# Down projection of a transformer layer as seven half-depth Strassen products with streamed float16 weights

## The chip, the cores and the metric

The kernel runs on the 8 cores of one Trainium2 chip. Each core computes two of the sixteen sequences by itself; no data goes between cores. The metric is the device time of the slowest core in microseconds (us). Tiles of 512 tokens are numbered from 0 to 7 on each core.

## The reference, cut to what is computed

One layer: attention over windows of 128 tokens, each looking at itself and at the window before it, then a gated feed-forward block, each followed by a residual sum and a layer norm.

```python
x = L0_attn_x                                              # 16 x 2048 x 1024
x = _layernorm(x + _L0_attn_ref(x, W_qkv, W_out))          # 16 heads of 64, windows of 128, causal, rotary
...
gate = jnp.einsum('bsd,hd->bsh', x, wg)                    # weights: int32 / 127, hidden size 3072
up = jnp.einsum('bsd,hd->bsh', x, wu)
h = jax.nn.silu(gate) * up
x = _layernorm(x + jnp.einsum('bsh,dh->bsd', h, wd))       # down projection, 3072 -> 1024
```

## The kernel before, in words

A core works through 8 tiles of 512 tokens (t = 0 to 7, four per sequence), software-pipelined across tiles. TensorE (PE) is programmed in one fixed order, and the other engines have programs of their own that meet it at semaphores.

For tile t at least 1, PE's program has three parts. **The attention stage** has eight steps p = 0 to 7. A step does pv (probabilities times values) of the step before, the scores of two units (2p and 2p+1), and one eighth of the down projection of the *previous* tile: `down(prev, p)` is 24 matmuls of 512 columns (24 chunks of 128 of the hidden size), with the token window w = p // 2 as the stationary operand and half of the output columns as the moving one. After p = 3, 5 and 7 the output projection `outp` of windows 0, 1 and 2 follows (16 matmuls). The down projection fills the time in which ScalarE (ACT) takes the exponential of the scores and VectorE (DVE) masks them; `pv` waits for the mask. **A short middle part** has the last window's output projection and the first projections (q, k, v) of the next tile. **The gate/up stage** has 24 steps hc, each with `gate_up(t, hc)` (16 matmuls) and, after 17 of them, one more projection of the next tile (8 matmuls). ACT takes the silu, DVE multiplies (`h_mul`) and writes chunk hc of `h_sb`. Tile 7 has no next tile, so its gate/up stage is bare; after it the down projection of tile 7 runs alone (t = NT in PE's loop), and its last rows end the program.

The down weights `wd` (24 chunks of 128 x 1024, 16 bit) are loaded once during tile 0 and stay. All loads that cast from 32 bit go through the queue of GpSimd (POOL), in one program order written by hand: at the head of an attention stage three gate/up loads (`gu_load`), `xt_load`, the next tile's inputs (`x16_load`, two), and three query/key weights (`qk_load`); later `xt_load` twice, three more `qk_load`; then in the gate/up stage one `gu_load` per step, three steps ahead, with `qk_load` between. SyncE (SP) issues the transposes of attention rows (`turn_attn`) and of y rows (`turn_y`), the rotations for the rotary embedding, and the stores of finished rows (`store`). On DVE `res_2` adds the residual to a finished half window from PSUM banks 6 and 7 and takes its statistics, `final` normalises it; ACT's `rstd_2` lies between.

## Time and profile before

| | |
|---|---|
| median of 3 runs | 1558.6 us (1558.47 to 1558.83) |
| profiled execution, span of the slowest core | 1556.0 us |
| lies around the span (1558.6 - 1556.0) | 2.6 us |
| PE busy | 1524.3 us, 98% of the span, 8888 matmuls |
| DVE, ACT, POOL busy | 40%, 30%, 14% |
| DMA moved | 205.68 MB, mean 132 GB/s |
| chain that ended last | PE 95%, DMA 2%, ACT 1%, DVE 1% |

The span is that of the profiled execution on its slowest core (core 4; all eight lie between 1551.5 and 1556.0 us). In the rows further down a line of the timeline gives start and duration in us, engine, line of the kernel, operation, output and inputs, and how many alike were merged; in brackets stands idle time before it and what ended it. Matmul durations include the pipeline (379 ns each), so the pace of PE is read from one start to the next. The tile beginning at 410.36 us is tile 2; tile 1 begins at 220.50 us.

### The profile page before, as it was taken

The page shows a single profiled execution, that of the slowest core. Times are in us where ns is not written, and L with a number is a line of the kernel's source. Part 1 is how long each engine was busy: PE and PEld are TensorE (multiplying, and loading weights), DVE is VectorE, ACT ScalarE, POOL GpSimd, SP SyncE. Part 2 cuts the span into 40 slices and gives each one's busy share as a digit, 9 for nine tenths or more (in the row PEclk, how much of TensorE's full clock was granted, in tenths as well). Part 3 has the DMA queues.
Part 4 walks back from the last instruction along what each step waited for, and adds up shares of the span by engine and source line. Part 5 has one row for each costly group of instructions (what it writes and reads, how often), then busy time and mean ns, then how long its engine had stood idle before and what let it go on. Part 6 is the DMA issues. An engine that isn't in the chain of part 4 may idle for free.

```text
span 1556.0 us, 24118 instructions; the slowest of 8 cores (1551.5 to 1556.0 us)
## 1 busy us (share of the span) xinstructions
PE 1524.3 (98%) x8888; PEld 725.9 (47%) x8888; DVE 623.9 (40%) x1041; ACT 462.8 (30%) x679; POOL 213.5 (14%) x398
## 2 busy tenths in 40 slices
PE   6899999999999999999999999999999999999998
PEld 2444445444454444544445444454445444455444
DVE  0663127423364323632247322572326623266213
ACT  1542233322333223332233322433224322233110
POOL 7002120011101111011110121101111011100100
PEclk9999999999999999999999999999999999999999
DMA  9998985498856989379883898748987489783911
GB/s 150 203 195 157 159 128 111 87 174 155 141 97 97 173 154 142 79 123 167 151 136 70 144 172 143 122 90 136 173 142 129 86 140 170 123 143 80 166 26 55
DMA packets 126531, 205.68 MB, mean 132 GB/s; under 512 B 56528, under 2 KB 64848, under 8 KB 126416
## 3 DMA queue, kind: packets, MB, share of 16 engines
q0 software_dynamic: 62624, 157.31, 64.4%
q1 hardware_dynamic: 63792, 46.82, 11.9%
q8 instruction: 73, 1.20, 0.3%
q14 instruction: 42, 0.34, 0.1%
HBM read 316.81 MB, written 16.78 MB: 214 GB/s over the span
## 4 chain that ended last, share of the span: by engine, by line
PE 95%; DMA 2%; ACT 1%; DVE 1%; issue 0%; POOL 0%; SPq 0%; DVEq 0%; ACTq 0%; POOLq 0%
PE sc L536 42%; PE dn L421 21%; PE dn L490 7%; PE dn L334 5%; PE pvb L334 5%; PE dn L341 3%; PE pvb L341 2%; PE sc L334 2%; PE sc L382 2%; PE pvb L401 2%; DMA wv<-wv_d 1%; DMA gu<-wgu_d 1%; PE sc L341 1%; DMA rotb<-qraw 0%; ACT wd L666 0%
## 5 line engine op out<-in xcount | busy, mean ns | idle before, releaser
L536 PE MATMUL sc<-y_fm,gu 128*128 128x512 bf16 (+1 forms) x2656 | 585.8, 376 | 1.9 <-DMA gu<-wgu_d 1.5
L536 PEld LDWEIGHTS sc<-y_fm,gu 128*128 128x128 bf16 x2656 | 258.5, 98 | 310.4 <-issue 2.8
L901 DVE TENSOR_TENSOR h_sb<-pt,sc 128x512 bf16<-128x512 bf16 x190 | 130.6, 688 | 622.3 <-PE sc L536 590.0
L421 PE MATMUL dn<-wd,h_sb 128*128 128x512 bf16 x1512 | 337.7, 379 | 0.0
L701 ACT ACTIVATE pt<-sc,consts 128x512 bf16<-128x512 f32 x190 | 130.6, 688 | 321.2 <-PE sc L536 321.1
L421 PEld LDWEIGHTS dn<-wd,h_sb 128*128 128x128 bf16 x1512 | 142.6, 98 | 169.7
L666 ACT ACTIVATE pt<-sc,consts 128x1024 f16<-128x1024 f32 x112 | 129.7, 1201 | 214.9 <-PE sc L382 214.9
L1044 POOL DMA_DIRECT2D gu<-wgu_d x165 | 87.7, 531 | 612.0 <-PE sc L536 571.9
L490 PE MATMUL dn<-wo,attn_fm 128*128 128x512 f16 x496 | 112.1, 379 | 0.0
L862 DVE SCALAR_TENSOR_TENSOR r<-dn,consts,y_tm 128x512 f32<-128x512 f32 x62 | 46.6, 751 | 107.7 <-PE dn L421 107.7
L805 DVE TENSOR_TENSOR pt<-pt,mask 128x1024 f16<-128x1024 f16 x112 | 74.6, 686 | 22.8 <-ACT pt L666 21.3
L1031 POOL DMA_DIRECT2D qk<-wqk_d x96 | 51.3, 538 | 214.4 <-PE sc L334 135.0
L334 PE MATMUL pvb<-x,qk 128*128 128x512 f16 x336 | 79.4, 379 | 0.0
L490 PEld LDWEIGHTS dn<-wo,attn_fm 128*128 128x128 f16 x496 | 48.5, 98 | 58.5 <-issue 1.1
L334 PE MATMUL dn<-x,qk 128*128 128x512 f16 x288 | 68.0, 379 | 0.0
L650 ACT CAST qraw<-pvb 128x512 f16<-128x512 f32 x47 | 27.7, 588 | 113.3 <-PE pvb L334 109.2
L650 ACT CAST qraw<-dn 128x512 f16<-128x512 f32 x46 | 27.0, 586 | 111.6 <-PE dn L334 111.6
L794 DVE TENSOR_TENSOR rotb<-rotb,cs 128x1024 f16<-128x1024 f16 x56 | 38.5, 688 | 43.6 <-DMA rotb<-qraw 43.6
L1025 POOL DMA_DIRECT2D xt<-x_tm x30 | 16.3, 555 | 260.9 <-DVE r L841 260.6
L334 PEld LDWEIGHTS pvb<-x,qk 128*128 128x128 f16 x336 | 32.9, 98 | 39.6
L844 DVE BATCH_NORM_STATS2 st<-r 128x6 f32<-128x512 f16 x64 | 44.4, 694 | 6.6
L382 PE MATMUL sc<-q_sb,k_sb 64*128 64x128 f16 x992 | 40.5, 218 | 5.3 <-DVE q_sb L796 5.3
(167 smaller groups left out, 1160.4 us busy)
## 6 DMA issues: line engine op xcount, KB each, us to landing
gu<-wgu_d POOLq DMA_DIRECT2D x165, 512.0 KB, 6.8
qk<-wqk_d POOLq DMA_DIRECT2D x96, 256.0 KB, 7.4
out_tm<-r SPq DMA_DIRECT2D x31, 512.0 KB, 3.5
rotb<-qraw SPq DMA_DIRECT2D x224, 64.0 KB, 5.6
xt<-x_tm POOLq DMA_DIRECT2D x30, 256.0 KB, 6.1
x<-x_fm POOLq DMA_DIRECT2D x14, 512.0 KB, 13.0
wd<-wgu_d POOLq DMA_DIRECT2D x12, 512.0 KB, 70.3
wd<-wd_d POOLq DMA_DIRECT2D x24, 256.0 KB, 10.8
```

Source lines behind the costliest of these rows:

```text
L334: mm = e.matmul(out=dst, lhsT=wt[:, dc * 128:(dc + 1) * 128], rhs=x_of(t, dc), start=(dc == 0), stop=(dc == DC - 1))
L341: mm = e.matmul(out=dst, lhsT=x_of(t, dc)[:, w * 128:(w + 1) * 128], rhs=wv[:, dc * 1024 + half * 512:dc * 1024 + (half + 1) * 512], start ...
L382: mm = e.matmul(out=sc[:, o0:o0 + 128], lhsT=k_sb[sub * 64:sub * 64 + 64, k0:k0 + 128], rhs=q_sb[sub * 64:sub * 64 + 64, q0:q0 + 128], sta ...
L421: mm = e.matmul(out=bank(D_BANK[p]), lhsT=h_sb[:, hc * TILE + w * 128:hc * TILE + (w + 1) * 128], rhs=wd[:, hc * 1024 + half * 512:hc * 10 ...
L490: mm = e.matmul(out=bank(o_bank(t, w, half)), lhsT=attn_fm[:, f * 128:(f + 1) * 128], rhs=wo[:, f * 1024 + half * 512:f * 1024 + (half + 1 ...
L536: mm = e.matmul(out=bank(b0 + part)[:, w0 * 128:w1 * 128], lhsT=wt[:, part * 1024 + dc * 128:part * 1024 + (dc + 1) * 128], rhs=y_fm[:, dc ...
L650: e.copy(out=raw_of(t, j)[:, (i % 2) * 512:(i % 2 + 1) * 512], in_=src).then_inc(G["qk_ev"], 1)
L666: e.activation(out=pt_of(t, u), in_=sc[:, sb0:sb0 + 1024], func=AF.Exp, bias=consts[:, 0:1], scale=consts[:, 5:6]).then_inc(G["exp"], 1)
L701: e.activation(out=a_sb[hc % 2], in_=bank(gu_bank(t, hc)), func=AF.Silu, scale=consts[:, 1:2]).then_inc(G["silu"], 1)
L805: e.tensor_tensor(out=p3, in0=p3, in1=maskb, op=ALU.min).then_inc(G["mask"], 1)
L901: e.tensor_tensor(out=h_sb[:, hc * TILE:(hc + 1) * TILE], in0=a_sb[hc % 2], in1=bank(gu_bank(t, hc) + 1), op=ALU.mult).then_inc(G["h"], 1)
L1044: e.dma_start(out=gu[r % 3][:], in_=wgu_d[n % HC]).then_inc(gu_ld[r % 3], 16)
```

## The change

The down projection of tile 0 stays as it was. From tile 1 on it is done by the seven products of Strassen's method in Winograd's form, applied once: tokens are split into two halves of 256, the hidden size into two halves of 1536 (12 chunks), the output columns into two halves of 512. A product is done whole for the token group g = 0 (128 tokens, 12 matmuls of 512 columns) and then for g = 1, so it is 24 matmuls, and a tile has 7 x 24 = 168 in place of 8 x 24 = 192.

- **Weights.** Besides three raw blocks of `wd` the method needs four differences of blocks. In tile 1 nine raw pieces are stored to device memory (`raw_stores`), DVE makes the differences in place (`weight_comb`, 12), and twelve more pieces are stored (`comb_stores`, four each after gate/up steps 5, 9 and 13). A piece is 512 KB; a product takes three. From then on the weights of every product are loaded again for every tile (`dw_load`, 21 a tile) into a ring of six places in the room of `wd`: that is two products. A place is free when both token groups have used it (`d_part`, `d_mm`).
- **Sums of h.** DVE makes two sums and a difference per pair of chunks during the second half of the gate/up stage (`h_sums`), and one large difference (`h_sum_4`) in step p = 2.
- **Sums of products.** Products 0, 1 and 2 accumulate in PSUM banks 6 and 7; after each, ACT copies both groups to SBUF (`down_copy`, 6 a tile) and POOL adds the residual (`add_y`, 8 adds a tile of 128x512). DVE adds the other four products (`down_sum`, 8 a tile). Statistics (`row_stats`) and `final` of all four windows move to the head of the next gate/up stage, and the stores with them.
- **Steps.** Product k runs in step p = k for k below 6; product 6 is split over p = 6 and 7. In tile 7 products 0 to 5 run in the steps and product 6 after the last pv. After the last gate/up stage the seven products of tile 7 run in another order with more PSUM banks.
- All 16-bit data become float16, and `h_mul` also applies the scale of the down weights.

```diff
-                    d_bank_free(t, p)
-                    down(prev, p, 0, HC)
+                        if p < 6:
+                            down_product(prev, p, 0)
+                            down_product(prev, p, 1)
+                        elif t < NT - 1:
+                            down_product(prev, 6, p - 6)
...
+            def down_product(t, k, g):
+                which = d_order(t)[k]
+                for part in range(D_PARTS):
+                    n = D_UNITS * (t - 1) + D_PARTS * k + part
+                    e.wait_ge(dw_ld[n % D_RING], 16 * (n // D_RING + 1))
+                    if part == 0:
+                        down_ready(t, k, g)
+                    for j in range(4):
+                        mm = e.matmul(out=bank(down_bank(t, which, g)), lhsT=h_of(which, 4 * part + j, g),
+                                      rhs=dw_home[n % D_RING][:, j * 512:(j + 1) * 512],
...
+                    if part == D_PARTS - 1:
+                        mm.then_inc(G["d_mm"], 1)
+                    elif g == 1:
+                        mm.then_inc(G["d_part"], 1)
...
+            def dw_load(t, u):
+                n = D_UNITS * (t - 1) + u
...
+                    if part < D_PARTS - 1:
+                        e.wait_ge(G["d_part"], 14 * (tb - 1) + 2 * k + part + 1)
+                    else:
+                        e.wait_ge(G["d_mm"], d_base(tb) + 2 * k + 2)
+                which, part = d_order(t)[u // D_PARTS], u % D_PARTS
+                e.dma_start(out=dw_home[n % D_RING], in_=wstr_d[which, part]).then_inc(dw_ld[n % D_RING], 16)
...
+            def down_feed(t, k):
+                for part in range(D_PARTS):
+                    dw_load(t, D_RING + D_PARTS * k + part)
+                if k < 3:
+                    add_y(t, k, 0)
+                    add_y(t, k, 1)
...
                     x16_load(t + 1, 1)
                     for i in range(3):
                         qk_load(t + 1, i)
+                if t == 1:
+                    raw_stores()
+                else:
+                    for k in range(4):
+                        down_feed(t - 1, k)
                 xt_load(4 * t + 2)
+                if t > 1:
+                    down_feed(t - 1, 4)
...
                     gu_load(24 * t + hc + 3)
+                    if t == 1 and hc in (5, 9, 13):
+                        comb_stores((hc - 5) // 4)
+                    if hc >= HC - 3 - D_RING:
+                        dw_load(t, hc - (HC - 3 - D_RING))
...
+                    if t > 1 and p < 3:
+                        down_copy(t - 1, p, 0)
+                        down_copy(t - 1, p, 1)
...
+                if t > 1:
+                    rstd_rows(t - 1, 0, WPT)
                 for hc in range(HC):
                     silu(t, hc)
...
+                    if t > 1 and 3 <= p < 6:
+                        down_sum(t - 1, p, 0)
+                        down_sum(t - 1, p, 1)
...
-            last_rows()
+            h_sum_4(NT - 1)
+            end_rows()
```

On POOL at the head of tile 2's attention stage there stands before (xt: tokens for the residual, x: inputs of the next tile, qk and gu: weights):

```order
L1044 DMA gu<-wgu_d 128x2048 [waits s_u_mm] x3
L1025 DMA xt<-x_tm 128x1024 [waits s_s_mm,s_r1]
L1011 DMA x<-x_fm 128x4x512 x2
L1031 DMA qk<-wqk_d 128x1024 [waits s_qk_mm] x3
L1025 DMA xt<-x_tm 128x1024 [waits s_r1] x2
L1031 DMA qk<-wqk_d 128x1024 [waits s_qk_mm] x3
```

and after the change (wd from wstr_d: one piece of down weights into its ring place):

```order
L1232 DMA gu<-wgu_d 128x2048 [waits s_u_mm] x3
L1213 DMA xt<-x_tm 128x1024 [waits s_s_mm,s_r1]
L1199 DMA x<-x_fm 128x4x512 x2
L1219 DMA qk<-wqk_d 128x1024 [waits s_qk_mm] x3
L1280 DMA wd<-wstr_d 128x2048 [waits s_d_part] x2
L1280 DMA wd<-wstr_d 128x2048 [waits s_d_mm]
L1292 TENSOR_TENSOR r_0<-wd,y_tm 128x512 [waits s_d_cp,s_out_st0,s_out_st2]
L1292 TENSOR_TENSOR r_1<-wd,y_tm 128x512 [waits s_d_cp,s_out_st1,s_out_st3]
```

The pieces for product 2 are issued behind the next tile's two input loads and three query/key weights, on the same queue; the additions of the residual stand behind them, before the next product's loads.

On PE in step p = 2 of tile 2 there stands before (pvb: attention output, sc: scores, dn: down projection):

```order
L401 MATMUL pvb<-vhat,pt 128x65 [waits s_mask]
L401 MATMUL pvb<-vhat,pt 128x65 x15
L382 MATMUL sc<-q_sb,k_sb 128x128 x16
L421 MATMUL dn<-wd,h_sb 128x512 [waits s_r2]
L421 MATMUL dn<-wd,h_sb 128x512 x23
```

and after:

```order
L451 MATMUL pvb<-vhat,pt 128x65 [waits s_mask]
L451 MATMUL pvb<-vhat,pt 128x65 x15
L432 MATMUL sc<-q_sb,k_sb 128x128 x16
L508 MATMUL dn<-wd,h_sb 128x512 [waits s_dw_ld0,s_d_cp]
L508 MATMUL dn<-wd,h_sb 128x512 x3
L508 MATMUL dn<-wd,h_sb 128x512 [waits s_dw_ld1]
L508 MATMUL dn<-wd,h_sb 128x512 x3
```

The step has 24 matmuls of this kind as before (the last sixteen are not shown), but every four of them now wait for a piece of weights that a DMA brings during the stage.

## Rows read from the trace of the kernel before

**Rows 1.** The page: busy time, share and instructions of each engine.

```profile
PE 1524.3 (98%) x8888; PEld 725.9 (47%) x8888; DVE 623.9 (40%) x1041; ACT 462.8 (30%) x679; POOL 213.5 (14%) x398
```

**Rows 2.** Timeline of PE, tile 2's attention stage: steps 0, 1, 2 and 7.

```profile
410.36 0.40 PE L382 MATMUL sc<-q_sb,k_sb 64*128 64x128 f16 x8
...
417.45 5.35 PE L421 MATMUL dn<-wd,h_sb 128*128 128x512 bf16 x24
422.64 0.65 PE L401 MATMUL pvb<-vhat,pt 128*128 128x65 f16 x16
...
423.78 5.35 PE L421 MATMUL dn<-wd,h_sb 128*128 128x512 bf16 x24
...
461.76 0.62 PE L382 MATMUL sc<-q_sb,k_sb 64*128 64x128 f16 x16
462.32 5.35 PE L421 MATMUL dn<-wd,h_sb 128*128 128x512 bf16 x24
467.51 3.62 PE L490 MATMUL dn<-wo,attn_fm 128*128 128x512 f16 x16
```

**Rows 3.** Timeline of POOL's queue at the head of the same stage.

```profile
411.53 0.53 POOL L1025 DMA_DIRECT2D xt<-x_tm  x1
412.05 1.51 POOL L1011 DMA_DIRECT2D x<-x_fm  x2
413.54 1.64 POOL L1031 DMA_DIRECT2D qk<-wqk_d  x3
```

**Rows 4.** DMAs issued from 411.6 to 416: count, KB each, us from issue to landing.

```profile
x<-x_fm POOLq DMA_DIRECT2D x2, 512.0 KB, 12.8
qk<-wqk_d POOLq DMA_DIRECT2D x3, 256.0 KB, 17.0
xt<-x_tm POOLq DMA_DIRECT2D x1, 256.0 KB, 7.7
```

**Rows 5.** Stages: start:end, length, busy PE, PEld, DVE, ACT, POOL, PEclk, DMA share, GB/s.

```profile
410.40:433.00 22.60, 22.60 (x199) 11.69 (x199) 12.40 (x22) 11.07 (x11) 4.17 (x7) 1.00 1.00 154
31.00:115.00 84.00, 76.09 (x576) 38.73 (x577) 52.81 (x94) 45.12 (x66) 1.60 (x3) 0.98 1.08 197
298.00:410.40 112.40, 112.40 (x523) 50.83 (x523) 29.18 (x44) 28.35 (x43) 18.05 (x34) 1.00 0.88 151
520.00:560.00 40.00, 40.00 (x187) 18.12 (x186) 12.34 (x19) 9.02 (x14) 7.43 (x14) 1.00 1.04 178
```

**Rows 6.** DMAs issued from 443.5 to 446: a store with no other load in flight.

```profile
out_tm<-r SPq DMA_DIRECT2D x1, 512.0 KB, 3.0
```

**Rows 7.** Stages (columns as in rows 5) around PE's idle time in tile 0.

```profile
72.00:75.20 3.20, 0.00 (x0) 0.00 (x0) 2.89 (x5) 0.65 (x2) 0.00 (x0) 0.94 1.08 161
75.20:76.80 1.60, 1.55 (x27) 1.39 (x28) 0.00 (x0) 1.06 (x2) 0.00 (x0) 0.50 1.12 166
76.80:78.90 2.10, 2.10 (x12) 0.91 (x10) 1.62 (x4) 0.82 (x1) 0.00 (x0) 0.66 1.09 157
```

**Rows 8.** Timeline of ACT, tile 2, step 7: the exponentials of two units.

```profile
462.26 2.30 ACT L666 ACTIVATE pt<-sc,consts 128x1024 f16<-128x1024 f32 x2 [2.88 <-PE sc L382]
```

**Rows 9.** Timeline of DVE, tile 2, step 7: the masks of the same units.

```profile
463.89 1.47 DVE L805 TENSOR_TENSOR pt<-pt,mask 128x1024 f16<-128x1024 f16 x2
```

**Rows 10.** Timeline of all engines: the end of the program.

```profile
1546.52 2.78 PE L432 MATMUL sc<-wd,h_sb 128*128 128x256 bf16 x24
...
1549.41 0.48 DVE L883 SCALAR_TENSOR_TENSOR r<-sc,consts,y_tm 128x256 f32<-128x256 f32 x1 [1.60 <-PE sc L432]
...
1551.96 1.00 DVE L894 TENSOR_SCALAR r<-r,ag,rs 128x512 f32<-128x512 f32 x2 [1.17 <-ACT rs L693]
1552.58 0.81 SPq L1205 DMA_DIRECT2D out_tm<-r  x2
```

**Rows 11.** The page's part 5: DVE's residual addition; part 6: gate/up loads.

```profile
L862 DVE SCALAR_TENSOR_TENSOR r<-dn,consts,y_tm 128x512 f32<-128x512 f32 x62 | 46.6, 751 | 107.7 <-PE dn L421 107.7
...
gu<-wgu_d POOLq DMA_DIRECT2D x165, 512.0 KB, 6.8
```

More of the change, by code:

```diff
@@ L1 @@
 import numpy as np
-import ml_dtypes
 import concourse.bass as bass
@@ L426, in down, with down_ready @@
                     mm.then_inc(G["d_mm"], 1)
-            def down_quarters(t):
-                for q in range(2):
-                    for hc in range(HC):
-                        mm = e.matmul(out=bank(QUARTER_BANK[q])[:, 0:256],
-                                      lhsT=h_sb[:, hc * TILE + 384:hc * TILE + 512],
-                                      rhs=wd[:, hc * 1024 + 512 + q * 256:hc * 1024 + 768 + q * 256],
-                                      start=(hc == 0), stop=(hc == HC - 1))
-                    mm.then_inc(G["d_mm"], 1)
+            def down_ready(t, k, g):
+                which = d_order(t)[k]
+                last = t == NT - 1
+                if which == WB11 and g == 0:
+                    e.wait_ge(G["h"], 24 * (t + 1) - 4)
+                elif which == WT2:
+                    e.wait_ge(G["hs"], 18 * t)
+                    e.wait_ge(G["d_cp"], 6 * (t - 1) + g + 1)
+                elif which == WT3:
+                    e.wait_ge(G["d_cp"], 6 * (t - 1) + 2 + g + 1)
+                elif which == WT4 and not last:
+                    e.wait_ge(G["d_cp"], 6 * (t - 1) + 4 + g + 1)
+                elif which == WT1 and not last:
+                    e.wait_ge(G["r1"], 8 * (t + 1) + g + 1)
+                elif which == WB22:
+                    e.wait_ge(G["s4"], t)
+                    e.wait_ge(G["r2"], 8 * t + (0 if last else 2) + g + 1)
+                elif which == WB21 and not last:
+                    e.wait_ge(G["r1"], 8 * (t + 1) + 2 + g + 1)
@@ new lines, in end_rows @@
+            def end_rows():
+                t = NT - 1
+                for k in (3, 4):
+                    for g in range(2):
+                        down_sum(t, k, g)
+                for w in (2, 3):
+                    row_stats(t, w)
+                for w in (2, 3):
+                    end_final(w)
+                for g in range(2):
+                    down_sum(t, 5, g)
+                for w in (0, 1):
+                    down_sum(t, 6, w)
+                    e.wait_ge(G["r2"], 8 * t + 7 + w)
+                    n = 8 + 8 * (t - 1) + 2 * END_ROWS.index(w)
+                    for half in range(2):
+                        e.bn_stats(out=st2[:, 12 * w + 6 * half:12 * w + 6 * half + 6],
+                                   in_=r2_row[w][:, half * 512:(half + 1) * 512]).then_inc(G["bn2"], 1)
+                    e.wait_ge(G["bn2"], n + 2)
+                    e.bn_aggr(out=ag2[:, 2 * w:2 * w + 2], in_=st2[:, 12 * w:12 * w + 12]).then_inc(G["ag2"], 1)
+                    end_final(w)
@@ new lines, in end_final @@
+            def end_final(w):
+                e.wait_ge(G["rstd2"], NT + 3 + END_ROWS.index(w))
+                parts = 2 if w == 1 else 1
+                for q in range(parts):
+                    hs = slice(q * 1024 // parts, (q + 1) * 1024 // parts)
+                    e.tensor_scalar(out=r2_row[w][:, hs], in0=r2_row[w][:, hs], scalar1=ag2[:, 2 * w:2 * w + 1],
+                                    scalar2=rs2[:, WPT + w:WPT + w + 1], op0=ALU.subtract,
+                                    op1=ALU.mult).then_inc(G["fin"], 1)
@@ L1062, in g0_loads, with raw_stores @@
                     e.dma_start(out=g0_home[hc], in_=wgu_d[hc]).then_inc(g0_ld[hc], 16)
+            def raw_stores():
+                e.wait_ge(G["wd"], 16 * HC)
+                for which, c0, n0 in ((WB11, 0, 0), (WB22, 12, 512), (WB21, 12, 0)):
+                    for j in range(D_PARTS):
+                        e.dma_start(out=wstr_d[which, j].rearrange("p (c n) -> p c n", c=4),
+                                    in_=wd3[:, c0 + 4 * j:c0 + 4 * j + 4, n0:n0 + 512]).then_inc(G["w_raw"], 16)
@@ new lines, in add_y @@
+            def add_y(t, k, g):
+                m = 6 * (t - 1) + 2 * k + g
+                e.wait_ge(G["d_cp"], m + 1)
+                blocks = [[(g, 0)], [(g, 1)], [(g + 2, 0), (g + 2, 1)]][k]
+                for w, half in blocks:
+                    if half == 0:
+                        e.wait_ge(out_st[w], 16 * t)
+                        if t == 1 and w < 2:
+                            e.wait_ge(out_st[w + 2], 16)
+                    e.tensor_tensor(out=r2_row[w][:, half * 512:(half + 1) * 512], in0=d_copy[m % 2],
+                                    in1=y_tm[:, w * 1024 + half * 512:w * 1024 + (half + 1) * 512],
+                                    op=ALU.add).then_inc(G["d_sum"], 1)
@@ L1118, in on_gpsimd @@
                             gu_load(24 * t + hc)
+                        if hc >= HC - D_RING:
+                            dw_load(t, hc - HC + D_RING)
+                    for k in range(5):
+                        down_feed(t, k)
                     break
```

388 lines of the change are left out of this document (243 added, 145 removed).

## The prediction

> **What bounds the kernel now.** I read the page first: PE is busy 1524.3 of 1556.0 us and its 8888 matmuls follow one another almost everywhere [rows 1]. So a matmul that is taken away is time, as long as nothing new makes PE wait. Next I read PE's timeline of one attention stage, because the change sits there. From one start to the next, 24 down matmuls take 422.64 - 417.45 = 5.19 us, or 0.216 us each, and pv with the scores takes 423.78 - 422.64 = 1.14 us [rows 2]. PE stands still nowhere in it. Then I read the queue that will have to bring the weights: POOL issues two input loads and three query/key loads at the head of the stage [rows 3], and these land late and in the order of issue: xt after 7.7 us, the inputs after 12.8, the query/key weights, which are only 256 KB each, after 17.0 [rows 4]. The last of them is there at about 414.6 + 17 = 432. The DMA engines are full all that time (share 1.00 from 410.4 to 433), and nearly full in the gate/up stage (0.88 and 1.04) [rows 5]. The spare capacity is on DVE and ACT (busy 29 and 28 of 112 us there), not on the DMA queue.
>
> **What is removed.** 24 of 192 matmuls in each of the tiles 1 to 7: 168 x 0.216 = 36.3 us, or 5.19 us a tile, all of it on PE's path. The order of PE's instructions shows the same count: 1368 full down matmuls remain of 1536.
>
> **The weights of product 2.** Products 0 and 1 find their six pieces in the ring, loaded in the gate/up stage before. The pieces of product 2 may go only when the second token group of product 0 has used a place, so they are issued when product 0 ends: 417.45 - 1.14 = 416.3, one after the other until about 417. In tiles 2 to 6 they stand behind the five loads of rows 3, on the same queue, which served its loads in order [rows 4]. PE wants them at 423.78, the start of step 2 [rows 2]. So they can't land before about 432. The store that was issued in this stretch has moved into the gate/up stage; I give it 1 us, so 431. The price of a piece: the densest stretch wrote 197 GB/s from sources twice as wide, so it read 394 GB/s [rows 5]; 512 KB take 1.3 us by reading and 2.7 us by writing. A piece is not cast, and a store of this size took 3.0 us with all its latency [rows 6], so I take 1.6 us, near the lower end. The three pieces land at 432.6, 434.2 and 435.8. The third is wanted at 423.78 + 8 x 0.216 = 425.5: 10.3 us late. PE's clock adds to it: after 3.2 us without a matmul the granted clock was 0.50 for 1.6 us and 0.66 for 2.1 us, that is 1.2 GHz for about half of it [rows 7], 0.8 + 0.7 = 1.5 us lost; some of that passes while PE waits for pieces anyway, so 1.2. **Per tile 11.5 us, in five tiles 57.5.** Bounds: with 1.3 us a piece and another microsecond gained on the queue, 9 us; with 2.7 us a piece, 16 us, and product 3 then starts short as well (its last piece comes 8.1 us after product 2's, and PE wants it after 6.3), 18 us. In tile 7 no input or query/key loads stand in front, and I take 0. Products 3 to 6 follow when the queue is empty; a place is free 7.5 us (two times 1.14 and 5.19) or, with an output projection between, 11 us before its use, against 3.0 for a lone store and 6.8 for a cast load of twice the reading [rows 2, 6, 11], so nothing is charged.
>
> **Steps 6 and 7.** Product 6 is split, so only 12 matmuls (2.6 us) lie between the scores and the next pv. The scores of a step end at 462.32, and the masks at 463.89 + 1.47 = 465.36 [rows 2, 8, 9]: 3.0 us. Before, 24 matmuls covered it; now PE waits about 0.6 us in five tiles. In tile 7 nothing lies there: 3.1 us, and about 1 us more for the transposed rows that the output projection takes right after. Together 7 us.
>
> **Tile 1.** Nine stores go out in the attention stage, where only loads with room wait behind them. The twelve of the gate/up stage matter: each burst of four stands in front of the next gate/up load. Such a load lands 6.8 us after its issue [rows 11]; it is issued when its place is free, two gate-ups (2 x 16 x 0.216) and 1.4 projections (8 x 0.216 each) before use, so 9.3 us, which leaves 2.5. A burst takes 4 x 1.3 = 5.2 us at least and 4 x 3.4 = 13.6 at the 154 GB/s of the full stretch [rows 5]. I take 2 us a store, less the 2.5 and what idle share there is: 4 us a burst, 12 in all (bounds 6 and 33).
>
> **The end.** After the last matmul (1546.52 + 2.78 = 1549.3) the program took 6.7 us to the end of its span [rows 10]. The new last link is longer: an addition of 512 columns (0.75 us, as in rows 11) and two statistics in place of 0.48 and one of half size, and the rows of the first group, whose chain is longer than the 12 matmuls beside it, in front: 2.5 us. The weights there are wanted at 1.57 MB in 5.19 us, 303 GB/s, below 394, and about 6.8 us pass from a free place to its use: 2 us (0 to 8). Together 4.5.
>
> **What is hidden.** ACT's copies (six a tile) follow the exponentials and end while PE does the other token group; DVE's sums of h fall into a stage in which DVE is busy 29 of 112 us [rows 5]. DVE's statistics of four windows now stand ahead of the first h product, and ACT's rstd ahead of the first silu: 0.4 us in five tiles, 2 us. POOL's eight additions have no row; the nearest is DVE's of the same size, 0.75 us [rows 11]. Four of them, after product 2, must end before the output projection of step 3 takes the banks, 8 us later (6.3 us of product 3's step and 1.7 of half a projection); up to 1.9 us each nothing waits, and I take 1.5. At 2.5 us each six tiles would lose 2.4 us. GPSIMD Engine Reference (the Trainium skill), section 3.1, gives 4497 ns for an addition of 2048 elements, so by an estimate 1.1 us for 512; by that the sum stays. No run here shows it yet.
>
> **The sum.** 1556.0 - 36.3 + 57.5 + 7 + 12 + 4.5 + 2 = 1602.7 us of span; the median of the runs lay 2.6 us over the profiled span, so **1605 us**.
>
> **Rivals.** *The pieces come in time.* If the queue let them through within 7 us, no product waits: 1556.0 - 36.3 + 7 + 6 + 4.5 + 2 + 2.6 = 1542 us. For it speaks that a lone 512 KB took 3.0 us [rows 6]; against it that a load of half that size took 17.0 us from the very same place in the queue [rows 4]. The point from which it decides: the change gains less than nothing as soon as product 2 is late by more than (36.3 - 25.5) / 5 = 2.2 us a tile. The Trainium skill, DMA: Bandwidth & Descriptors, section on the anatomy of one DMA on the gpsimd path, fits 2.0 us plus bytes over 436 GB/s; an estimate by it is 5.6 us for three pieces, in time, and then 1542 us. The trace disagrees where the queue is full: 17.0 us for 256 KB. *Starved all through.* Pieces at 2.7 us: five tiles at 18 us and tile 7 a like sum: 1605 + 32 + 18 = 1655 us. For it speaks the share of 1.00 at the head of the stage and 1.04 in the gate/up stage, where six more pieces a tile and the moved stores come in; against it that a piece reads half of what a cast load reads. *Some of the matmuls are not saved* is excluded by the count.
>
> **Chances.** The wait at product 2 as worked out, 1580 to 1645: 0.65. In time, 1530 to 1550: 0.17. Starved, above 1645: 0.11. Between, a wait of 1 to 5 us, 1550 to 1580: 0.07. The low end of the range, 1548, cuts through the second case, and the high end, 1645, leaves the third out. About 0.2% is what a measurement of this kernel can tell from no change: faster by more 0.18, within 0.04, slower 0.78.
>
> **What would show it.** In the changed profile: PE idle at the first down matmul of step 2 in tiles 2 to 6, some 8 to 12 us, released by the DMA into wd, with a granted clock of 0.50 after it; pieces issued there landing after 14 us or more, behind the query/key loads; tile 7 without it; gate/up matmuls of tile 1 waiting a few microseconds three times. I am wrong if PE's waits for the pieces sum to under 11 us, if it waits in the gate/up stages instead, or if ACT, DVE or POOL release PE's longest waits.

## The result, and the profile after

The changed kernel is slower: 1673.8 and 1661.7 us against 1558.6 us, a ratio of 1.0676 (95% interval 1.0564 to 1.0788), some 105 us. In other executions the cores of one die ran at a lower clock for hundreds of microseconds, whatever the kernel, and these are left out of all ratios; in the profiled one cores 0 to 3 did so for a while too (0.80 between 360 and 440 us on core 2, 0.94 on core 4), so the account below is made on core 4, span 1657.0 us. Times worked out from a ratio are the ratio times 1558.6.

The page of the profiled execution (slowest core, span 1672.3 us): the busy line, then part 5's groups with count, busy time, mean ns, and the idle time before them, then part 6's DMAs.

```profile
PE 1540.7 (92%) x8696; PEld 714.6 (43%) x8696; DVE 733.8 (44%) x1183; ACT 477.0 (29%) x685; POOL 371.8 (22%) x622
...
L614 PE MATMUL sc<-y_fm,gu 128*128 128x512 f16 (+1 forms) x2656 | 600.1, 382 | 23.9 <-DMA gu<-wgu_d 23.7
...
L508 PE MATMUL dn<-wd,h_sb 128*128 128x512 f16 x624 | 156.1, 406 | 54.1 <-DMA wd<-wstr_d 54.0
...
gu<-wgu_d POOLq DMA_DIRECT2D x165, 512.0 KB, 8.2
wd<-wstr_d POOLq DMA_DIRECT2D x147, 512.0 KB, 8.6
...
out_tm<-r SPq DMA_DIRECT2D x17, 512.0 KB, 9.2
```

PE had been busy for 98% of the span [rows 1] and is now for 92%. It waits for two DMA streams: the streamed pieces and, though the change doesn't touch them, the gate/up weights. The DMAs that share the stages with the pieces take longer: a gate/up load 8.2 us in place of 6.8 [rows 11], an output store 9.2 in place of 3.5 (medians of the two pages).

Core 4's table of PE's waits (what waited, for what: us in total, times, longest):

```profile
PE dn L508 <- DMA wd<-wstr_d: 51.3, 7, 10.5
PE sc L614 <- DMA gu<-wgu_d: 32.4, 16, 5.4
PE pvb L406 <- DMA wv<-wv_d: 12.1, 1, 12.1
PE dn L568 <- DMA attn_fm<-attn_tm: 9.8, 2, 7.7
PE dn L568 <- DVE wd L996: 6.9, 6, 1.1
PE pvb L451 <- DVE pt L914: 5.9, 6, 3.2
```

The third (value weights at the program's start) was there before, with 14.6 us. The rest, 106 us, is new but for 1.5 us of waits for gate/up weights. PE's timeline of core 4 in tile 2's attention stage shows the largest, at the place that answers to [rows 2]:

```profile
446.67 0.62 PE L432 MATMUL sc<-q_sb,k_sb 64*128 64x128 f16 x16
456.98 7.08 PE L508 MATMUL dn<-wd,h_sb 128*128 128x512 f16 x24 [9.69 <-DMA wd<-wstr_d]
...
471.53 3.61 PE L568 MATMUL dn<-wo,attn_fm 128*128 128x512 f16 x16 [1.15 <-DVE wd L996]
```

Product 2 waits 9.69 us, and its 24 matmuls then take 7.08 us where those of [rows 2] took 5.35: 1.7 us more. POOL's queue on core 4 shows why; the three pieces are issued from 438.74 on, right behind the five loads (below the queue, the pieces one by one, with the time from issue to landing):

```profile
435.48 1.50 POOL L1199 DMA_DIRECT2D x<-x_fm  x2
436.95 1.64 POOL L1219 DMA_DIRECT2D qk<-wqk_d  x3
438.74 0.54 POOL L1280 DMA_DIRECT2D wd<-wstr_d  x1
439.61 0.53 POOL L1280 DMA_DIRECT2D wd<-wstr_d  x1 [0.33 <-issue]
440.45 0.53 POOL L1280 DMA_DIRECT2D wd<-wstr_d  x1 [0.32 <-issue]
...
wd<-wstr_d POOLq DMA_DIRECT2D x1, 512.0 KB, 18.0
wd<-wstr_d POOLq DMA_DIRECT2D x1, 512.0 KB, 19.0
wd<-wstr_d POOLq DMA_DIRECT2D x1, 512.0 KB, 19.8
```

PE goes on at 456.98, when the first of them is there, 18.0 us after its issue, much as the query/key loads of [rows 4] landed. The other two land at 458.64 and 460.30, and the matmuls that need them, the fifth and the ninth, start right behind, at 458.77 and 460.44. The granted clock in between (stretches of core 4: start:end, length, busy PE, PEld, DVE, ACT, POOL, PEclk, DMA share, GB/s):

```profile
456.98:458.70 1.72, 1.72 (x4) 0.41 (x4) 0.00 (x0) 0.00 (x0) 0.00 (x0) 0.50 1.10 337
458.70:460.40 1.70, 1.70 (x5) 0.43 (x4) 0.00 (x0) 0.00 (x0) 0.00 (x0) 0.58 1.04 364
```

So the first eight matmuls run at or near half clock, but PE would have had to stand and wait for the second and third piece anyway. The delay of 9.69 + 1.7 us is nearly all the lateness of the third piece, 11.3 us, and in this tile next to nothing of it is the clock. In tiles 3 to 6 the wait is 10.52, 9.99, 9.30 and 8.94 us and the third piece is 11.6, 11.3, 10.4 and 10.8 us late. In tile 1's gate/up stage and in tile 7's attention stage the same timeline shows:

```profile
347.10 5.47 PE L614 MATMUL sc<-y_fm,gu 128*128 128x512 f16 x16 [5.44 <-DMA gu<-wgu_d]
372.97 6.17 PE L614 MATMUL sc<-y_fm,gu 128*128 128x512 f16 x16 [4.87 <-DMA gu<-wgu_d]
399.21 5.02 PE L614 MATMUL sc<-y_fm,gu 128*128 128x512 f16 x16 [4.52 <-DMA gu<-wgu_d]
...
1496.81 5.76 PE L568 MATMUL dn<-wo,attn_fm 128*128 128x512 f16 x16 [7.68 <-DMA attn_fm<-attn_tm]
1506.78 0.65 PE L451 MATMUL pvb<-vhat,pt 128*128 128x65 f16 x16 [3.18 <-DVE pt L914]
1509.59 6.19 PE L568 MATMUL sc<-wo,attn_fm 128*128 128x512 f16 x16 [1.61 <-DMA attn_fm<-attn_tm]
```

A group of 16 matmuls that follows a wait of 4.5 to 7.7 us takes 5.0 to 6.2 us in place of 3.61, and the last row's group is slow too, behind three waits in a row. The granted clock says the same (columns as above):

```profile
372.97:379.14 6.17, 6.17 (x17) 2.27 (x18) 0.00 (x0) 0.69 (x1) 0.00 (x0) 0.58 1.04 154
530.00:570.00 40.00, 36.72 (x170) 16.18 (x169) 13.14 (x19) 9.02 (x14) 6.87 (x13) 1.00 1.02 198
```

The first is a group behind a 4.87 us wait: 0.58, so mostly at the lower level of 1.2 GHz. The second is tile 2's gate/up stage with its short waits: the clock stays at 1.00 (2.4 GHz), but 3.3 us are lost, with the DMA engines at a share of 1.02.

### The profile page after: what moved, and what is told of

The parts are those of the page before. It is cut to its first block, busy times and chain, and to the rows that moved or that the text cites. A ratio compares the mean times of both kernels' runs of the same rounds, so it can differ in the third digit from the quotient of the medians.

```text
span 1672.3 us, 24824 instructions; the slowest of 8 cores (1647.0 to 1672.3 us)
## 1 busy us (share of the span) xinstructions
PE 1540.7 (92%) x8696; PEld 714.6 (43%) x8696; DVE 733.8 (44%) x1183; ACT 477.0 (29%) x685; POOL 371.8 (22%) x622
## 4 chain that ended last, share of the span: by engine, by line
PE 75%; DMA 18%; issue 3%; DVE 2%; POOL 1%; ACT 0%; DVEq 0%; SPq 0%; POOLq 0%; ACTq 0%
PE sc L614 35%; PE dn L508 9%; DMA gu<-wgu_d 8%; DMA wd<-wstr_d 7%; PE dn L568 7%; PE dn L384 5%; PE pvb L384 4%; PE dn L391 3%; PE pvb L391 2%; PE sc L384 2%; PE dn L466 2%; DMA attn_fm<-attn_tm 2%; PE pvb L451 1%; PE sc L432 1%; PE sc L391 1%
## 5 line engine op out<-in xcount | busy, mean ns | idle before, releaser
L614 PE MATMUL sc<-y_fm,gu 128*128 128x512 f16 (+1 forms) x2656 | 600.1, 382 | 23.9 <-DMA gu<-wgu_d 23.7
L614 PEld LDWEIGHTS sc<-y_fm,gu 128*128 128x128 f16 x2656 | 259.7, 99 | 347.2 <-issue 72.4
L1075 DVE SCALAR_TENSOR_TENSOR h_sb<-sc,consts,pt 128x512 f16<-128x512 f32 x190 | 142.6, 751 | 528.1 <-PE sc L614 503.5
L803 ACT ACTIVATE pt<-sc,consts 128x512 f16<-128x512 f32 x190 | 130.5, 687 | 351.1 <-PE sc L614 347.7
L508 PE MATMUL dn<-wd,h_sb 128*128 128x512 f16 x624 | 156.1, 406 | 54.1 <-DMA wd<-wstr_d 54.0
L568 PE MATMUL dn<-wo,attn_fm 128*128 128x512 f16 x496 | 117.5, 392 | 15.5 <-DMA attn_fm<-attn_tm 10.4
L1280 POOL DMA_DIRECT2D wd<-wstr_d x147 | 79.2, 539 | 176.9 <-PE dn L508 146.8
L508 PEld LDWEIGHTS dn<-wd,h_sb 128*128 128x128 f16 x624 | 60.7, 102 | 135.0 <-issue 82.3
L914 DVE TENSOR_TENSOR pt<-pt,mask 128x1024 f16<-128x1024 f16 x112 | 103.9, 955 | 27.4 <-ACT pt L748 27.4
L508 PE MATMUL dn<-wd 128*128 128x512 f16 x456 | 105.2, 388 | 1.0 <-DMA wd<-wstr_d 1.0
L508 PEld LDWEIGHTS dn<-wd 128*128 128x128 f16 x456 | 43.8, 99 | 55.2 <-issue 11.7
L903 DVE TENSOR_TENSOR rotb<-rotb,cs 128x1024 f16<-128x1024 f16 x56 | 38.5, 688 | 57.5 <-DMA rotb<-qraw 56.9
## 6 DMA issues: line engine op xcount, KB each, us to landing
x<-x_fm POOLq DMA_DIRECT2D x14, 512.0 KB, 13.2
```

What stands on the lines that cost most here:

```text
L508: mm = e.matmul(out=bank(down_bank(t, which, g)), lhsT=h_of(which, 4 * part + j, g), rhs=dw_home[n % D_RING][:, j * 512:(j + 1) * 512], st ...
L568: mm = e.matmul(out=bank(o_bank(t, w, half)), lhsT=attn_fm[:, f * 128:(f + 1) * 128], rhs=wo[:, f * 1024 + half * 512:f * 1024 + (half + 1 ...
L614: mm = e.matmul(out=bank(b0 + part)[:, w0 * 128:w1 * 128], lhsT=wt[:, part * 1024 + dc * 128:part * 1024 + (dc + 1) * 128], rhs=y_fm[:, dc ...
L803: e.activation(out=a_sb[hc % 2], in_=bank(gu_bank(t, hc)), func=AF.Silu, scale=consts[:, 1:2]).then_inc(G["silu"], 1)
L914: e.tensor_tensor(out=p3, in0=p3, in1=maskb, op=ALU.min).then_inc(G["mask"], 1)
L1075: e.scalar_tensor_tensor(out=h_sb[:, hc * TILE:(hc + 1) * TILE], in0=bank(gu_bank(t, hc) + 1), scalar=consts[:, 2:3], in1=a_sb[hc % 2], op ...
```

## The experiments

Theories. **A**: product 2's pieces are late because of their place in POOL's queue. **B**: they are late because the DMA engines are full, whatever the queue. **D**: the waits for gate/up weights come from what moved into that stage or was added there, the output stores and tile 1's piece stores, and not from the streamed pieces. **F**: POOL's additions cost time on DVE. All kernels stand on a base in which the transposing DMAs are plain copies (the second one on the kernel before, with the same copies).

### The base

```diff
-e.dma_start(out=afm3[:, 4 * half:4 * half + 4, :], in_=attn_tm[...], transpose=True)
+e.dma_start(out=afm3[:, half:8:2, :], in_=attn_tm[...].rearrange("p (c n) -> p c n", c=4))
```

> The base of the experiments. Changed kernel, in which SP's transposing DMAs (of the attention output and of y) are plain copies of the same bytes in runs of 256 bytes, from the same queue and at the same place, so that attention and feed-forward get their features in a wrong arrangement; nothing else differs. If the transposing DMAs play no part of their own in the loss: within 1% of the changed kernel (1655 to 1680), product 2 waiting about 10 us in tiles 2 to 6. Rival: the transposes were slow because the pieces crowd them (7.65 us waited in tile 7, 2.8 in tile 1), and copies pass: up to 15 us less, 1645 to 1660.

Measured: ratio 1.0735 (1.0692 to 1.0779), 1673 us. PE's waits on its slowest core: 52.6 us for pieces, 41.5 for gate/up weights, 11.3 for attention copies, 5.7 for the sums. The base behaves as the changed kernel does; that a DMA transposes plays no part that the intervals, which overlap, could show, and the wait of 7.1 us for attention rows in tile 7 stays with plain copies.

### The removed matmuls alone

```diff
+if t and hc in (9, 10, 11):
+    continue
```

> Kernel before, in which the down projection of tiles 1 to 7 leaves out 3 of its 24 hidden chunks (168 matmuls of 512 columns in place, as many as the change saves; this part of the sum is missing in its output), and SP's transposing DMAs are plain copies as in the base. If a removed matmul is its full 0.216 us of time, as the prediction has it: 1558.6 - 36.3 = 1522 us. Rival: the loads set the pace, and with shorter steps PE waits for them, or the clock falls: 1530 to 1550.

Measured: 0.9767 (0.9749 to 0.9784), 1522 us, 36.3 us less. The granted clock is 0.997 to 0.998 on all cores. This term of the sum holds, with an interval of 2.7 us to either side: what is taken from PE's path is time.

### All the added parts taken away, one after another

The base without any piece loaded after tile 1:

```diff
 def dw_load(t, u):
+    if n >= D_RING:
+        return
```

> The base, in which the six ring places are loaded once, in tile 1, and never again: all later products multiply by the same six pieces, so the outputs of tiles 1 to 7 are wrong in this part too; the stores in tile 1, the additions, the sums and every matmul stay. Theories A and B alike: all waits for pieces (50 us at product 2, 5 us in tile 7), the gate/up waits of tiles 2 to 6 (13 us) and the cold clock after them go: 1565 to 1585 us, and what is left over 1522 us is tile 1, the sums and the end. Rival C (the extra work of POOL and the slower masks on DVE, or the clock for another reason, carry a large part): still over 1600 us.

Measured: 1.0188 (1.0153 to 1.0223), 1588 us, 85 us under the base. The waits for pieces and for the sums are gone, those for attention copies fall from 11.3 to 1.9, and PE is busy 1507.1 us in place of 1525.6 with the same matmuls: 18.5 us less of slow matmuls, part of which had lain under the landing of product 2's later pieces. But PE's waits in the table now begin with

```profile
PE sc L615 <- DMA gu<-wgu_d: 41.5, 20, 7.5
```

as many as in the base, and 20.4 us of them in tiles 2 to 6, where the base has 23.3. Here my expectation fell: I had put the gate/up waits of tiles 2 to 6 down to the pieces, and they hardly change without them. What else is new in that stage are the four output stores; I spread them (one behind each of the rotations 3 to 6) and took all piece loads and the piece stores of tile 1 away as well:

```diff
-if t > 1 and j in (1, 2):
-    store(t - 1, 2 * j - 2)
-    store(t - 1, 2 * j - 1)
+if t > 1 and 3 <= j < 7:
+    store(t - 1, j - 3)
...
 def dw_load(t, u):
+    return
...
-if t == 1:
-    raw_stores()
...
-if t == 1 and hc in (5, 9, 13):
-    comb_stores((hc - 5) // 4)
```

> The base without all that the change adds to the DMA queues: no stores of weight pieces in tile 1 and no piece loaded (the products multiply by what lies in the ring's places; wrong in this part), and with the output stores one by one in the later part of the gate/up stage. What is left of the change is its arithmetic: 168 matmuls fewer, the sums on DVE, the copies on ACT and the additions on POOL. The kernel without pieces after tile 1 took 1589; less 14 for the stores of the output and 20 to 25 for tile 1 gives 1545 to 1555, some 25 us over the 1524.5 us that 168 matmuls fewer give by themselves. Rival: gate/up waits remain for another reason: over 1565.

Measured: 0.9924 (0.9911 to 0.9937), 1547 us. Gate/up waits are still 15.2 us, 13.2 of them in tiles 2 to 6. Then, without the output stores of tiles 1 to 6:

> The kernel without piece stores and piece loads, and also without the output stores of tiles 1 to 6. Theory D: the 15 us of waits for gate/up weights that it had fall under 4 us, and the time is 1530 to 1537: what is left over the 1524.5 us of 168 matmuls fewer are 5.6 us of masks that PE waits for in steps 6 and 7 and a few us at the end. Rival: something in the arithmetic alone costs more: 1542 to 1550.

Measured: 0.9850 (0.9835 to 0.9865), 1535 us. One gate/up wait is left, in tile 0, where the kernel before has one of 1.5 us:

```profile
PE pvb L451 <- DVE pt L913: 5.6, 6, 3.2
PE sc L432 <- DVE q_sb L904: 5.6, 3, 2.6
PE sc L613 <- DMA gu<-wgu_d: 2.1, 1, 2.1
```

So the arithmetic of the change, with its sums, copies and additions, costs 13 us over the 1522 of fewer matmuls, of which the masks in steps 6 and 7 are 5.6 (the 1522 includes output stores, which this kernel lacks in tiles 1 to 6).

### The output stores and tile 1's stores in the changed kernel

The first piece of the diff above alone, on the base:

> The base, but the four output stores of a tile (2 MB), which the change has moved to the first third of the gate/up stage of the next tile in two pairs, go one by one later in that stage, with the rotations 3 to 6. Theory D (that burst makes the gate/up waits of tiles 2 to 6, some 22 of the 41.5 us of PE's waits for gate/up weights; they stood unchanged without any streamed pieces): these waits fall under 8 us, and with their cold clock about 20 us go: 1655. Rival: the stage is full whatever the order, since before it already stood at shares of 1.02 to 1.06 for half its length, and the waits only move: within 6 us of the base, 1668 to 1680.

Measured: 1.0647 (1.0612 to 1.0682), 1659 us, 14 less; gate/up waits 24.2 in place of 41.5 (in tiles 2 to 6 8.0 in place of 23.3). And the output stores of tiles 1 to 6 left out:

> The base without the output stores of tiles 1 to 6 (their rows are missing in the output). Theory D (these stores, moved by the change into the gate/up stage, make PE's waits for gate/up weights in tiles 2 to 6): of the 41.5 us of such waits only tile 1's 17 to 19 us stay, and the time is 18 to 25 us under the base: 1650 to 1657. Rival: the six pieces a tile in that stage carry half of it: the waits of tiles 2 to 6 stay over 8 us, and the time is 1660 to 1668.

Measured: 1.0574 (1.0545 to 1.0603), 1648 us, 25 less. What core 5 has left of gate/up waits is

```profile
PE sc L614 <- DMA gu<-wgu_d: 12.9, 7, 5.0
```

and the last of them lies at 417.50 us, in tile 1's stage; tiles 2 to 6 have none, with all their pieces still coming in. With the stores and no pieces these tiles wait 20.4 us, with the pieces and no stores not at all: for them theory D is shown, its rival (pieces carry half of it) is out. Then tile 1's twelve stores one by one:

```diff
-if t == 1 and hc in (5, 9, 13):
-    comb_stores((hc - 5) // 4)
+if t == 1 and 2 <= hc < 14:
+    comb_store(hc - 2)
```

> The base, but the twelve stores of combined weights in tile 1's gate/up stage go one behind each gate/up load instead of four behind every fourth, and the first pieces wait only for those stores that they overwrite or read. Theory D1 (a burst of four in front of a load makes the three waits of 5 to 7 us, 17 in all, and a wait on POOL for the last burst the third of them): they fall under 6 us, and with their cold clock 12 to 18 us go: 1657 to 1663. Rival: what the stores move (6 MB into a stage that is already full) is the cost, wherever they stand: the waits come in twelve small parts, the same in sum, and the time stays within 5 us of the base.

Measured: 1.0697 (1.0671 to 1.0723), 1667 us, 6 less, with overlapping intervals. Between 300 and 420 us PE's gate/up waits are 11.6 us in seven parts (0.47 to 3.25) in place of 17.2 in three. Only a third of these waits was the burst; that the rest is 6 MB through a stage that is full is argued, not shown. The rival was nearer.

### The queue, or the engines

Pieces first on POOL (the guards for tile 1 left out):

```diff
-x16_load(t + 1, 0)
-x16_load(t + 1, 1)
-for i in range(3):
-    qk_load(t + 1, i)
-for k in range(4):
-    down_feed(t - 1, k)
+down_feed(t - 1, 0)
+down_feed(t - 1, 1)
+x16_load(t + 1, 0)
+down_feed(t - 1, 2)
+x16_load(t + 1, 1)
+down_feed(t - 1, 3)
+for i in range(3):
+    qk_load(t + 1, i)
```

> The base (changed kernel with plain copies for the transposing DMAs), only POOL's order in the attention stages of tiles 2 to 6 differs: the pieces of products 2 and 3 go before the first input load, those of product 4 before the second and those of product 5 before the query/key loads. Theory A (queue order: product 2's pieces are late because they stand behind five loads): the five waits of about 10 us at product 2, 50 us on PE, fall to under 2 us each, and with their cold clock 55 to 65 us go against the base: 1600 to 1615 us. Theory B (the DMA engines are full whatever the order): the loads behind are late instead, waits of the same sum appear at products 4 to 6 or at the first projections of the next tile, and the time stays within 15 us of the base: 1650 to 1675.

Measured: 1.0581 (1.0513 to 1.0649), 1649 us, 24 less: between the two. The three pieces of product 2, with none of the five loads in front, land a median of 7.0 us after their issue, against 19.3 in the base. Product 2 no longer waits; the output projection of step 5 does, 5.77 us in tile 2 and 5.20 in tile 3, for rows that come from *another* queue (PE's timeline in tile 2, then the DMAs issued from 464 to 476 us: count, KB each, us to landing):

```profile
488.98 5.73 PE L568 MATMUL dn<-wo,attn_fm 128*128 128x512 f16 x16 [5.77 <-DMA attn_fm<-attn_tm]
```

```profile
wd<-wstr_d POOLq DMA_DIRECT2D x4, 512.0 KB, 10.2
qk<-wqk_d POOLq DMA_DIRECT2D x3, 256.0 KB, 13.5
x<-x_fm POOLq DMA_DIRECT2D x1, 512.0 KB, 7.5
attn_fm<-attn_tm SPq DMA_DIRECT2D x2, 128.0 KB, 13.7
```

Two copies of 128 KB on SP's own queue take 13.7 us (median) while POOL's loads run. The mirror image of it is product 2's pieces on SP's queue, with POOL's order as it was:

```diff
+if 1 < t < NT - 1:
+    first_pieces(t - 1)      # on SP: wait for product 0, then the three pieces
```

> The base, but product 2's three pieces of tiles 2 to 6 are issued from SP's queue instead of POOL's; everything on POOL keeps its order. Theory A (order in one queue): a second queue passes by the five loads, product 2 waits under 3 us a tile, and 40 to 60 us go: 1605 to 1630. Theory B (the engines themselves are full): the pieces share the engines with the loads and come late all the same, 6 us or more a tile: 1640 to 1670.

Measured: 1.0661 (1.0613 to 1.0708), 1662 us, 11 less, in theory B's range. In tile 2 the pieces land a median of 10.4 us after their issue (19.3 in the base, on POOL's queue). On core 4 product 2 waits 14.9 us in five tiles in place of 52.6, but product 3, whose pieces stand behind the same five loads on POOL, now waits 26.0. So a queue that passes the five loads by is worth some 9 of the 19 us, and having these loads behind the pieces some 12 (7.0 us above); what is left, against 3.0 for a lone store of this size [rows 6], is other transfers in flight. The Trainium skill, DMA: Bandwidth & Descriptors, section "Issuing engines are not separate DMA queues", says that DMAs started by the scalar, sync or gpsimd engine run on the same 16 DMA engines and interleave; both traces agree (13.7 and 10.4 us from SP's queue). Whether these engines or the memory behind them, which all eight cores read at the same time, set the pace, no run here separates.

With the second input load and the query/key loads behind all the pieces:

```diff
+down_feed(t - 1, 0)
+down_feed(t - 1, 1)
+x16_load(t + 1, 0)
+down_feed(t - 1, 2)
+down_feed(t - 1, 3)
 xt_load(4 * t + 2)
...
 down_feed(t - 1, 4)
+x16_load(t + 1, 1)
+for i in range(3):
+    qk_load(t + 1, i)
+if t == 1:
+    raw_stores()
```

> The base, but in the attention stages of tiles 2 to 6 the first input load stands behind the pieces of products 2 and 3, and the second input load and the three query/key loads behind the last pieces (product 6). In the kernel that moved the pieces forward less far, product 2 no longer waited (from 52.6 us to about 1), but some 30 us of waits came back at the output projection of step 5, whose attention copies took 15 us on SP's queue while the second input load, three pieces and the three query/key loads ran. Theory A (order; the stage as a whole has room, with shares of 0.00 to 0.4 toward its end): with those loads out of the way the attention copies land in time too, waits in the stage fall under 5 us a tile, and the time is 1610 to 1630. Theory B (full engines): the wait moves once more, to the projections at the stage's end or to the copies of step 7, 5 us a tile or more, and the time stays at 1640 to 1655, where the other order was.

Measured: 1.0372 (1.0333 to 1.0411), 1617 us, 57 less. Theory A's number. Pieces and attention copies come in time in tiles 2 to 6; what remains in their attention stages are DVE's sums:

```profile
PE dn L568 <- DVE r L996: 10.5, 6, 2.7
PE dn L568 <- DVE wd L996: 6.5, 6, 1.1
```

The first of these rows is new. The edit moves tile 1's raw stores too, and in tile 1 PE now waits 4.5 us for attention copies in place of 2.3. The stage has room for its transfers, if those that are wanted first go first.

### The additions on POOL

> The base, in which POOL's eight additions a tile from tile 3's stage on take 8 columns in place of 512 (the rest of the residual is missing in the output); all waits and counts stay. Theory F (these additions slow DVE, whose masks rose from 686 to 955 ns, and hold back the sums that the output projection of step 3 waits for, 5.7 us): masks are back under 0.75 us in the stages of tiles 3 to 7, the waits for the sums are gone, and 6 to 12 us go: about 1665. Rival: the masks are slow for another reason, or the time that they cost is hidden behind the waits for pieces, which simply grow by it: within 4 us of the base.

```diff
-e.tensor_tensor(out=r2_row[w][:, half * 512:(half + 1) * 512], in0=d_copy[m % 2],
+e.tensor_tensor(out=r2_row[w][:, half * 512:half * 512 + c], in0=d_copy[m % 2][:, 0:c],     # c = 8
```

Measured: 1.0702 (1.0683 to 1.0721), 1668 us, 5 less with overlapping intervals, so the time doesn't tell theory F from its rival. The waits do: the mean mask takes 734 ns in place of 958, and of the waits for the sums only tile 2's 1.1 us is left, where the additions are whole. Step 3 of tile 2 in the changed kernel (core 4), then step 3 of tile 3 here (the fourth line gives the shortest, median and longest of the two masks in ns):

```profile
465.13 4.49 POOL L1292 TENSOR_TENSOR wd<-wd,y_tm 128x512 f32<-128x512 f32 x4
466.28 4.50 DVE L914 TENSOR_TENSOR pt<-pt,mask 128x1024 f16<-128x1024 f16 x2 [0.56 <-ACT pt L748]
470.70 1.27 DVE L996 TENSOR_TENSOR wd<-wd,dn 128x512 f32<-128x512 f32 x2
...
L914 DVE TENSOR_TENSOR pt<-pt,mask x2: 679/2290/3901, 466.3 to 470.1; 128x1024 f16<-128x1024 f16 x2
```

```profile
679.45 0.66 POOL L1293 TENSOR_TENSOR wd<-wd,y_tm 128x8 f32<-128x8 f32 x4
680.60 0.69 DVE L914 TENSOR_TENSOR pt<-pt,mask 128x1024 f16<-128x1024 f16 x1 [0.56 <-ACT pt L748]
681.69 0.69 DVE L914 TENSOR_TENSOR pt<-pt,mask 128x1024 f16<-128x1024 f16 x1 [0.40 <-ACT pt L748]
```

Two masks beside POOL's additions take 4.50 us in place of 1.4, and the sums that the output projection wants stand behind them on DVE. It is the first mask alone: it starts at 466.28 and ends after 3.90 us, 0.56 us behind the last addition, and the second takes its usual 0.68. The Trainium skill, SBUF — State Buffer, section "SBUF: two separate sides", describes the port pair of VectorE and GpSimd as a lock that one of them holds for a whole instruction while the other blocks; the trace agrees, and it shows besides that a mask that waits is passed over from one addition to the next.

### The edits together

Loads last, output stores one by one, tile 1's stores one by one:

> The base with three edits at once: loads last as in the kernel before this one in the list, the four output stores one by one in the later part of the gate/up stage, and the combined-weight stores of tile 1 one by one. If the three costs are separate they add: what the first gives, and 14 and 5 us less: 1590 to 1612 us; still slower than before (1558.6). Rival: they compete for the same full stage, so that the pieces of the next tile or the gate/up weights come later: 1615 to 1635.

Measured: 1.0265 (1.0238 to 1.0292), 1600 us: 57 + 14 + 6 would have been 77, and it is 73. The costs add, as far as intervals of some 4 us can tell. Last, tile 7, where five gate/up loads that run ahead (`gx_load`) stand among the pieces:

```diff
-for k in range(1, 4):
-    down_feed(t - 1, k)
-    gx_load(2 + k)
+for k in range(1, 4):
+    down_feed(t - 1, k)
...
+for hc in range(3, 8):      # behind window 1's attention copies
+    gx_load(hc)
```

> The kernel with the three edits (loads last, output stores one by one, combined-weight stores one by one), and in tile 7's attention stage the five early gate/up loads into other tiles' space stand behind the attention copies of window 1, instead of between the pieces. Theory B2 (a full set of engines delays whatever is in flight, also on another queue: in tile 7 the output projection of step 5 waits 7.2 us for attention copies that run beside three of these loads and nine pieces): the wait falls under 2 us, its cold clock of 2.7 us goes with it, and the time is 8 to 10 us under the 1601 us of the kernel with three edits: 1588 to 1596. Rival: the pieces alone delay the copies, or the five loads, now later, hold back the first gate/up matmuls of tile 7: 1598 to 1606. Either way slower than before (1558.6).

Measured: 1.0226 (1.0199 to 1.0254), 1594 us, with intervals that overlap the former's. Not shown: on core 4 the wait of 6.63 us at step 5's projection is gone, but one of 9.86 us stands at the projection of step 7, whose copies the five loads now run beside, and the core's span is 1588.4 in place of 1588.3. That the loads delay the copies is seen a second time; that the edit gains anything isn't.

## Why the prediction was wrong

The direction was right, with its mechanism; the time, 1605 us, was 57 to 69 us too low, and the range ended at 1645. Point by point, on core 4 of the changed kernel:

| term | predicted | measured |
|---|---|---|
| matmuls removed | -36.3 | -36.3 (1522 alone) |
| product 2 in tiles 2 to 6 | 57.5 (10.3 + 1.2 a tile) | 59 (third piece late by 55 in all, 3 of slow clock) |
| tile 1's stores | 12 | 17 waited + 6 clock, and 2 + 2 at its output projection = 27 |
| output stores in the gate/up stage | 0 (-1 a tile) | 16, no clock |
| attention rows on SP's queue in tile 7 | 1 | 9.3 + 4.7 clock = 14 |
| masks, steps 6 and 7 | 6 | 5.9 |
| sums that the output projection waits for | 0 | 7 |
| pieces in tile 7 and at the end | 2 | 5 |

The measured column sums to 97, and core 4's span is 101 us longer than before. (The predicted 4.5 us for the last rows' chain and for rstd have no row of their own after.) The clock terms of the other rows are the groups of 16 matmuls behind the waits, over their usual 3.61 us. At product 2 the waits on record are 48.4 us and the groups 10.3 us too long, but most of these 10.3 lie under the landing of the second and third piece.

**Right.** The place of the main wait, its cause in POOL's queue, its size (third piece 10.3 us late against 10.4 to 11.6), and its sum. That some of the slow clock passes while PE waits for pieces anyway is right too, and it is more than I took: 6 us charged, 3 measured. The landing of a transfer was read from one that had stood in the same place [rows 4], not from its size; the 3.0 us of a lone store [rows 6], and the fit of the Trainium skill (DMA: Bandwidth & Descriptors, the anatomy of one DMA on the gpsimd path) that would have brought the pieces in time, were the wrong guides, as the text argued. Right too that PE waits for the masks about as worked out, and that all 36.3 us of matmuls are time. That products 3 to 6 wait for nothing in tiles 2 to 6 came true for another reason than the one given: the queue was not empty, product 3's pieces landed 16.5 to 17.7 us after their issue in tile 2, and only product 2's own delay hid it. Where product 2 was helped, product 3 waited 26.0 us.

**Wrong: the store that moved.** The step that failed worst is one sentence: "The store that was issued in this stretch has moved into the gate/up stage; I give it 1 us, so 431." I credited the stage that the stores left and did not charge the one that they entered, four a tile, 2 MB, in a stage whose share I had quoted as 0.88 and 1.04 [rows 5]. They cost 16 us of waits on core 4; without them the tiles 2 to 6 have no gate/up wait (25 us less on the base). The moved stores are named in the rival "Starved all through", but the sum puts them at nothing, and the part on what is hidden works out no reason for that.

**Mis-sized: tile 1.** "I take 2 us a store, less the 2.5 and what idle share there is: 4 us a burst". PE waited 4.5 to 5.4 us a burst, so the wait was near; the clock, 1.4 to 2.6 us behind each, was charged at product 2 only. 1.85 us more near the stage's end and 2 + 2 us for the attention rows that come beside the nine raw stores were not charged at all: "only loads with room wait behind them" looked at POOL's queue alone. The upper bound, 33, held it.

**Missed: the attention rows on the other queue.** "In tile 7 no input or query/key loads stand in front, and I take 0." That was nearly right for pieces (2.8 us of waits), but gate/up loads and nine pieces fill the engines there, and PE waits 9.3 us for the attention rows, which SP's queue brings. I had asked only who stands in front *in the same queue*. This also is why "pieces in time" would not have given 1542: with them in time the attention rows were next (1649 us), and with both in time in tiles 2 to 6 it was 1617 us.

**Mis-sized: the additions.** Each took 1.12 us, under the limit of 1.9, as estimated. But the limit looked at POOL alone: they run as DVE starts its masks, two masks take three times as long, and the sum behind them is 1.15 us late, in each tile.

**The chances.** 0.11 above 1645 was too little: the bounds I had written out (product 2 up to 18, tile 1 up to 33) reached 1658 when taken together (32 and 21 us over what I took), and the range should have taken in that these costs share one cause, the full DMA engines, and so come together.

Over all, the base's 115 us over 1558.6 are, step by step: -36 matmuls, +13 arithmetic, +12 output stores spread over a full stage, +41 their burst and tile 1's stores, +85 the pieces. Even with every transfer of pieces gone, and the output stores spread, 1547 us are left: 12 us of the 36. No order that I tried brings the streamed form under 1594.

## What to carry to other kernels

When a change moves or adds a transfer, charge the stage that it enters by that stage's DMA share, not only the stage that it leaves, and ask of every small transfer there, on any queue, when it is wanted. A load's landing time is best read from a load at the same place in the queue. A wait of 4.5 us or more on PE cost 1.4 to 2.6 us beyond itself in slow matmuls here, but next to nothing where PE would have had to wait again within them.

## What the runs showed of the hardware that I had not expected

- A queue of its own protects a small transfer only in part: 128 KB from SP took 13.7 us beside POOL's loads, against 4.7 us for the same two copies of tile 2 (medians) in the kernel with the loads last.
- What a wait costs in slow matmuls isn't a function of the wait alone: groups of 16 matmuls (3.61 us) took 3.61 behind a wait of 2.67 us, 4.93 behind one of 3.25, but 3.61 behind 3.37, then 5.47 behind 5.44, 6.17 behind 4.87 and 6.06 behind 6.65.
- Slow matmuls can be free: product 2's first eight in tile 2 ran at a granted clock of 0.50 and 0.58, and the pieces for the fifth and the ninth landed 0.13 and 0.14 us before these started.
- Of two fp16 masks on DVE beside POOL's fp32 additions the first took 3.90 us, against 0.69 without them.
